# Routed tiles of one and of two experts, and two result banks for the whole shared tiles

## The chip, the cores and the metric

The kernel runs on one core of a Trainium2 chip. Its engines work side by side, each on its own list of instructions: PE (matmuls; PEld is its loading of weights), DVE, ACT and POOL (elementwise work; POOL also issues indirect DMAs) and SP (issues the other DMAs). They wait for each other by semaphores. The metric is the time of the device in microseconds, and lower is better.

## The reference

x has 8 batches of 1024 nodes with 128 features, in all 8192 tokens.

```python
def _L0_ffn_ref(x, Wr, W1s, b1s, W2s, b2s, W1p, b1p, W2p, b2p):
    B, S, D, F, E, K = (8, 1024, 128, 512, 8, 2)
    gelu = lambda t: jax.nn.gelu(t, approximate=False)
    shared = gelu(x @ W1s + b1s) @ W2s + b2s
    rw = jax.nn.softmax(x @ Wr, axis=-1)
    topw, topi = jax.lax.top_k(rw, K)
    topw = topw / jnp.sum(topw, axis=-1, keepdims=True)
    mask = jnp.sum(jax.nn.one_hot(topi, E, dtype=topw.dtype) * topw[..., None], axis=-2)
    h = gelu(jnp.einsum('bsd,edf->bsef', x, W1p) + b1p)
    priv = jnp.einsum('bsef,efd->bsed', h, W2p) + b2p
    routed = jnp.einsum('bsed,bse->bsd', priv, mask)
    return shared + routed
x = x + _L0_gnn_ref(_layernorm(x, axis=-1), adj, ...)
x = x + _L0_ffn_ref(_layernorm(x, axis=-1), ...)
```

The graph part (an aggregation over nodes, two layers, two batch norms) comes first. The change touches the second part alone.

## The kernel before

The graph part takes the first 200 us or so. Then come the shared tiles: 16 tiles (NT) of T = 512 tokens. For each, `rows_out(t)` (DVE) normalises, `pay_high` (ACT) and `pay_low` (DVE) cut the rows into two f16 parts, `rows_t(t)` (PE) transposes them into a bank, `turned(t)` (ACT) copies that out, `logits(t)` (PE) makes the router's products. `rows_t` uses banks 5 and 6 in turn. The first WHOLE = 6 tiles are whole: `shared_up(t)` (four chunks of three f16 matmuls), one gelu a chunk (`gelus_whole`), and `whole_down(t)` with f32 matmuls into bank 4. The other ten are parted: two gelus a chunk (`gelus_parted`), a low part on DVE (`shared_low`), and `parted_down` with three f16 passes into banks 4 and 5. `shared_out(t)` (DVE) adds the result and increments `ffn_out`; a down product waits for the `ffn_out` that frees its bank. Only bank 4 serves the whole tiles, so `whole_down(t)` waits for `shared_out(t - 1)`. `turn_back(t)` (PE) and `x2_steps` (DVE) bring in the last six tiles of the graph part's result.

After each half of eight tiles DVE chooses two experts for each token (`choose(s)`), ACT takes the exponential, PE counts the ranks (`ranks(s)`, into banks 6 and 7), DVE weighs and places (`weigh(s)`, `place(s)`). POOL then scatters the half's rows by indirect DMA, one block of 128 tokens each (`dispatch`), into the DRAM table `first_rows`, where each expert has a segment of RCAP rows. A block waits for its tile's `shared_out`. Between the first blocks POOL also computes inverse roots (`row_roots`), for which `rows_out` waits. After shared tile WHOLE, `make_tables` (DVE) works out for each routed tile its expert (`tile_e`) and first row (`tile_row`); the cut of the experts' bias (`cut_bias`) follows it.

The routed part has two phases, for each token's first and second expert. A phase has TILES = 39 tiles of TR = 256 rows, each of one expert; an expert's last tile is filled up with rows of another or with spare rows, and 39 is the most that eight experts can need. For tile i SP issues a transposing DMA into a ring of four (`turn_first`, `turn_second`) and a load of the rows into a ring of eight. PE does up(i + 2) and then the down product of i (`routed_up`, `routed_down`), ACT the gelus and a high part (`gelu_routed`, `high_first`), DVE the other parts and the weighted sum (`low_first`, `cut_second`, `weighted_sum`), and POOL scatters two blocks of 128 rows, into `second_rows` in the first phase (`pass_on`) and into the result in the second (`give_back`). ACT and DVE run loops of eight tiles with the rest written out; PE's list is written out in full. PE reads the experts of six tiles at a time into registers (`fetch`). The second phase starts when all rows of the first have been passed on.

The order on each engine is that in which the code is written: there is no scheduler.

## Time and profile before

| | us |
|---|---|
| median of 3 runs | 655.79 (655.79 to 656.97) |
| the profiled execution | 656.68 |
| its span, first to last instruction | 654.7 |
| PE busy | 536.6 (82%) |
| DVE busy | 434.9 (66%) |
| ACT busy | 348.5 (53%) |
| POOL busy | 313.9 (48%) |
| mean granted TensorE clock | 0.92 of full |

A row of a timeline has the start and the length in us, the engine, the line, the operation with output and input, and how many instructions were merged. In brackets stands the idle time of that engine ahead of it and what ended it. A start in the text is a time from the start of the span.

### The profile page before, as it was taken

The numbers are of one execution on the slowest core, as the hardware profiler recorded it, in microseconds if no ns is written. First come the engines' busy times: TensorE is split into PE (matmuls) and PEld (weight loads), VectorE is DVE, ScalarE is ACT, GpSimd is POOL, SyncE is SP. The second block draws the span as 40 slices with busy tenths as digits, with TensorE's granted clock in tenths as the row PEclk, the third lists the DMA queues.
The fourth block names the chain that finished last, engine by engine and source line by source line (L and its number), as shares of the span: only waits on it lengthen the run. The fifth ranks groups of instructions, "written<-read, shape, count | busy, mean of one in ns | idle before, by whom it ended". The sixth has DMA issues, their size and how long they took to land.

```text
span 654.7 us, 16865 instructions
## 1 busy us (share of the span) xinstructions
PE 536.6 (82%) x4899; PEld 388.4 (59%) x4899; DVE 434.9 (66%) x1057; ACT 348.5 (53%) x664; POOL 313.9 (48%) x284
## 2 busy tenths in 40 slices
PE   5939999997795596777879738999999399999991
PEld 3514344443333375565557627888888288898990
DVE  2977997544468969857866417677777077687780
ACT  4711132222674583374669526666676077676760
...
GB/s 257 315 152 19 47 146 142 243 17 128 176 0 1 1 2 25 75 56 28 50 305 103 105 86 205 228 198 187 223 228 154 44 128 134 139 126 127 141 90 0
DMA packets 100339, 79.10 MB, mean 121 GB/s; under 512 B 49258, under 2 KB 90659, under 8 KB 100275
## 3 DMA queue, kind: packets, MB, share of 16 engines
...
q14 instruction: 26, 0.20, 0.1%
HBM read 34.04 MB, written 36.72 MB: 108 GB/s over the span
## 4 chain that ended last, share of the span: by engine, by line
PE 52%; DVE 17%; issue 9%; DMA 6%; POOL 5%; ACT 5%; SPq 2%; ACTq 1%; POOLq 0%; DVEq 0%
PE bank L1191 13%; PE bank L1190 13%; PE bank L1192 12%; PE bank L1264 4%; PE bank L1234 3%; PE bank L1326 3%; DMA region<-first_rows 2%; POOL result L538 2%; POOL first_rows L521 2%; DVE st L777 1%; DVE region L758 1%; DMA second_rows<-store 1%; DVE st L915 1%; ACT region L698 1%; DVE store L820 1%
## 5 line engine op out<-in xcount | busy, mean ns | idle before, releaser
L1190 PE MATMUL bank<-region 128*128 (+3 forms) x1288 | 306.5, 261 | 45.7 <-DMA region<-first_rows 15.6
L1191 PE MATMUL bank<-region 128*128 (+3 forms) x1288 | 310.3, 262 | 0.1
L1192 PE MATMUL bank<-region 128*128 (+3 forms) x1288 | 309.4, 261 | 0.0
L698 ACT ACTIVATE region<-bank,vec 128x256 f32<-128x256 f32 x312 | 130.0, 471 | 102.7 <-PE bank L1192 72.8
L1190 PEld LDWEIGHTS bank<-region 128*128 128x128 f16 (+1 forms) x1288 | 127.9, 99 | 80.8 <-issue 53.3
L1136 DVE TENSOR_TENSOR region<-region 128x512 f16<-128x512 f32 x156 | 108.1, 693 | 86.4 <-ACT region L707 74.4
L1191 PEld LDWEIGHTS bank<-region 128*128 128x128 f16 (+1 forms) x1288 | 127.9, 99 | 29.8 <-issue 7.0
L1192 PEld LDWEIGHTS bank<-region 128*128 128x128 f16 (+1 forms) x1288 | 128.3, 100 | 28.7 <-issue 2.4
L529 POOL DMA_INDIRECT second_rows<-store x78 | 81.3, 1043 | 52.9 <-DVE store L1158 33.6
L538 POOL DMA_INDIRECT result<-store x78 | 81.5, 1046 | 49.2 <-DVE store L1158 26.7
L521 POOL DMA_INDIRECT first_rows<-store,idx x48 | 48.3, 1007 | 50.1 <-DVE store L1083 37.6
L582 ACT ACTIVATE region<-bank,vec 128x512 f32 (+1 forms) x32 | 21.9, 686 | 56.5 <-PE bank L1234 56.5
L653 ACT ACTIVATE region<-bank,vec 128x512 f32<-128x512 f32 x80 | 47.0, 721 | 7.1 <-DVE region L1078 7.0
L707 ACT ACTIVATE region<-region 128x512 f16<-128x512 f32 x78 | 49.4, 633 | 0.3 <-ACT region L698 0.2
L1158 DVE SCALAR_TENSOR_TENSOR store<-bank,store 128x128 f32<-128x128 f32 x156 | 47.0, 344 | 3.5 <-PE bank L1192 3.5
L461 POOL TENSOR_TENSOR rstd<-sm,mhalf 128x8 f32<-128x8 f32 (+1 forms) x12 | 25.0, 2092 | 44.7 <-DVE sm L772 44.7
L461 POOL TENSOR_TENSOR bna<-bnv,mhalf 128x2 f32<-128x2 f32 (+1 forms) x2 | 1.3, 640 | 84.4 <-DVE bnv L877 46.2
L1264 PE MATMUL bank<-store,w2t 128*128 128x512 f32 x64 | 31.9, 645 | 7.8 <-ACT store L608 7.0
L1078 DVE TENSOR_TENSOR region<-region 128x512 f16<-128x512 f32 x40 | 26.9, 688 | 15.5 <-ACT region L653 15.4
L1412 PE MATMUL bank<-region,ones 128*128 x156 | 34.3, 220 | 2.2 <-DVE store L1158 1.3
L521 POOL DMA_INDIRECT first_rows<-region,idx x16 | 16.3, 1022 | 38.6 <-DVE store L1035 34.2
L1147 DVE CAST region<-region 128x512 f16<-128x512 f32 x78 | 34.3, 440 | 0.0
...
## 6 DMA issues: line engine op xcount, KB each, us to landing
...
```

What stands on the lines that cost most here:

```text
L521: pool.indirect_dma_start(xs, bass.IndirectOffsetOnAxis(idx[:, blk:blk + 1], 0), pay[blk // PB][:, blk % PB * RW:(blk % PB + 1) * RW], Non ...
L529: pool.indirect_dma_start(xs2, bass.IndirectOffsetOnAxis(row[:, AT:AT + 1].bitcast(i32), 0), row, None, bounds_check=E * RCAP - 1, oob_is_ ...
L538: pool.indirect_dma_start(out, bass.IndirectOffsetOnAxis(row[:, WHO - D:WHO - D + 1].bitcast(i32), 0), row[:, 0:D], None, bounds_check=TOK ...
L653: ins = nc.scalar.activation(o[:, c * T:(c + 1) * T], bank[c][:, :], ACT.Gelu, bias=vec[:, VEC["b1s"][0] + c:VEC["b1s"][0] + c + 1], scale ...
L698: nc.scalar.activation(h32[:, 2 * T * u + c * TR:2 * T * u + (c + 1) * TR], bank[2 * u + c // 2][:, c % 2 * TR:(c % 2 + 1) * TR], ACT.Gelu ...
L707: nc.scalar.activation(hb_hi[r % RING4][:, 0:2 * TR], h32[:, 2 * T * u:2 * T * u + 2 * TR], ACT.Copy).then_inc(hi_a, 1)
L1136: tt(hb_lo[r % RING4][:, w], h32[:, 2 * T * (r % 2) + w.start:2 * T * (r % 2) + w.stop], hb_hi[r % RING4][:, w], ALU.subtract).then_inc(lo ...
L1158: ins = stt(y, bank[4 + r % RING4][:, j * D:(j + 1) * D], row[:, j, weight:weight + 1], y, ALU.mult, ALU.add)
L1190: mm(o, lh, rh, start=start, stop=False)
L1191: mm(o, lh, rl, start=False, stop=False)
L1192: return mm(o, ll, rh, start=False, stop=stop)
L1264: ins = mm(bank[u][:, :], w2t[:, w], hr[u][:, g * T:(g + 1) * T], start=g == 0, stop=g == HG - 1)
```

## The change

- A phase has 32 tiles of one expert (WHOLES) and four of two experts (MIXED), 36 in all. A mixed tile is two halves of 128 rows, each with an entry of its own in `tile_e` and `tile_row` (40 entries a phase). Its up products, gelus, transposes and loads are issued for each half; its bias and down products take the half's expert.
- An expert gets whole tiles for its full 256 rows and, where the rest is over 128 rows, one more. `make_tables` makes both sets of entries.
- WHOLE goes from 6 to 8. `whole_down(t)` writes bank 4 + t % 2 and waits for one `shared_out` less; `rows_t` has bank 6 alone.
- `shared_up(2)` stands ahead of `ranks(0)`, and `shared_up(6)` and `shared_up(7)` ahead of `ranks(1)`.
- `shared_out(2)` stands inside the x2 steps, ahead of tile 13.
- PE reads eight experts at a time.

The core of the diff:

```diff
-TILES = (TOK + E * (TR - 1)) // TR
+WHOLES = TOK // TR
+MIXED = E // 2
+TILES = WHOLES + MIXED
+ENTRIES = WHOLES + 2 * MIXED
-WHOLE = 6
+WHOLE = 8
-GROUP = 6
+GROUP = RING8
+        def parts_of(i):
+            return [i] if i < WHOLES else [WHOLES + 2 * (i - WHOLES) + j for j in range(RB)]
...
+            def turn(table, ph, i):
+                u, parts = i % RING4, parts_of(i)
+                size = TR // len(parts)
+                turned_rows = xt_ring[u].rearrange("p (s n) -> p s n", s=2)
+                for j, n in enumerate(parts):
+                    sp.dma_start_transpose(turned_rows[:, :, j * size:(j + 1) * size],
+                                           rows_of(table, ph * ENTRIES + n, size, slice(0, D)).bitcast(f16)).then_inc(xt_loaded[u], 16)
...
             turned(NT - 1)
+            gelus_whole(6)
+            gelus_whole(7)
             exponentials(1)
...
+                    for j, number in enumerate(numbers):
+                        e = experts.of(number)
+                        ins = nc.scalar.activation(h32[:, 2 * T * u + c * TR + j * size:2 * T * u + c * TR + (j + 1) * size],
+                                                   bank[2 * u + c // 2][:, c % 2 * TR + j * size:c % 2 * TR + (j + 1) * size], ACT.Gelu,
+                                                   bias=vec[:, ds(e * FC + VEC["b1p"][0] + c, 1)], scale=1.0 / WSCALE)
+                    ins.then_inc(gelu_done, 1)
...
+                for rows_, size in ((padded, TR), (halves, P)):
+                    sh = size.bit_length() - 1
+                    link(ts(small_i[:, :], count_of[:, :], float(P - 1), None, ALU.add))
...
+                sums_of(ends, padded)
+                over = pe(nine)
+                nc.vector.memset(over[:, :, 0:1], 0.0)
+                link(ts(over[:, :, 1:], pe(ends[:, :]), -float(TOK), 0.0, ALU.add, ALU.max))
+                link(tt(pe(left), over[:, :, 1:], over[:, :, 0:E], ALU.subtract))
+                link(tt(left, left, halves[:, :], ALU.add))
+                link(tt(left, left, padded[:, :], ALU.subtract))
+                link(tt(at_end, halves[:, :], left, ALU.subtract))
+                nc.vector.memset(over[:, :, E:], float(E * RCAP))
+                link(tt(over[:, :, 0:E], pe(at_end), pe(first_at[:, :]), ALU.add))
+                link(tt(pe(delta_half), over[:, :, 1:], over[:, :, 0:E], ALU.subtract))
+                link(tt(delta_half, delta_half, left, ALU.subtract))
+                sums_of(ends_half, left)
                 for k in range(PHASES):
+                    for first, n, last, step in ((0, WHOLES, ends, delta), (WHOLES, 2 * MIXED, ends_half, delta_half)):
+                        cmp = prod[:, 0:n * E].rearrange("p (t e) -> p t e", e=E)
...
-            x2_steps(AHEAD, NT)
-            shared_out(4, 2)
+            x2_steps(AHEAD, AHEAD + 3)
+            shared_out(2)
+            x2_steps(AHEAD + 3, NT)
...
             choose(1)
-            shared_out(4, 5)
+            shared_out(5)
             weigh(1)
             place(1)
+            shared_out(6)
+            shared_out(7)
             for c in range(FC):
                 shared_low(0, WHOLE, c)
             shared_step(0, WHOLE)
...
-                if t >= 2:
-                    pe.wait_ge(xt_out, t - 1)
-                o = bank[5 + t % 2][:, :].bitcast(f16)
+                if t:
+                    pe.wait_ge(xt_out, t)
+                o = bank[6][:, :].bitcast(f16)
...
-                    pe.wait_ge(ffn_out, t + RING)
+                    pe.wait_ge(ffn_out, t + 1)
                 for j in blocks:
-                    o = bank[4][:, j * D:(j + 1) * D]
+                    o = bank[4 + t % 2][:, j * D:(j + 1) * D]
...
+            shared_up(2)
             ranks(0)
-            shared_up(2)
...
             whole_down(5, (2, 3))
+            shared_up(6)
+            shared_up(7)
+            ranks(1)
+            whole_down(6)
+            whole_down(7)
             shared_up(WHOLE)
-            ranks(1)
             shared_up(WHOLE + 1)
-            pe.wait_ge(ffn_out, WHOLE + RING)
             parted_down(0, WHOLE)
...
+                    for j, e in enumerate(experts_of):
+                        l = (wall[:, ds(e * 2048 + W1S + c * P, P)], wall[:, ds(e * 2048 + W1L + c * P, P)])
+                        x_ = (xt_ring[r][:, j * size:(j + 1) * size], xt_ring[r][:, TR + j * size:TR + (j + 1) * size])
+                        at = c % 2 * TR + j * size
+                        ins = three_pass(bank[2 * u + c // 2][:, at:at + size], l, x_, True, True)
+                    ins.then_inc(up_done, 1)
```

Three places show how instructions stand on their engines. The first is ACT at the end of the second half of the rows, around the exponential (`wprep<-wprep 128x32`). Before:

```order
110 L643 ACTIVATE region<-bank,vec 128x512 [waits up_done] x2
111 L632 ACTIVATE region<-bank 128x2x512 [waits row_t]
112 L636 ACT_TABLE_LOAD
113 L636 ACTIVATE wprep<-wprep 128x32 [waits exp_in]
114 L684 UNCONDITIONAL_BRANCH
```

Of the change:

```order
110 L663 ACTIVATE region<-bank,vec 128x512 [waits up_done] x2
111 L652 ACTIVATE region<-bank 128x2x512 [waits row_t]
112 L663 ACTIVATE region<-bank,vec 128x512 [waits up_done,down_done]
113 L663 ACTIVATE region<-bank,vec 128x512 [waits up_done] x3
114 L663 ACTIVATE region<-bank,vec 128x512 [waits up_done,down_done]
115 L663 ACTIVATE region<-bank,vec 128x512 [waits up_done] x3
116 L656 ACT_TABLE_LOAD
117 L656 ACTIVATE wprep<-wprep 128x32 [waits exp_in]
118 L706 UNCONDITIONAL_BRANCH
```

The eight gelus of tiles 6 and 7 moved out of the loop (sixteen there) to a place ahead of the exponential.

The second is PE at `ranks(1)` (the three matmuls from `wprep`). Before, with up(6) ahead of it and up(7) behind:

```order
L1190 MATMUL bank3<-region2,region1 128x512 [waits gelu_done]
L1191 MATMUL bank3<-region2,region1 128x512
L1192 MATMUL bank3<-region2,region1 128x512
L1303 MATMUL bank6<-wprep,upto16 128x512 [waits oh_ready]
L1304 MATMUL bank6<-wprep,ones16 128x512
L1305 MATMUL bank7<-wprep,ones16 128x16
L1190 MATMUL bank0<-region2,region1 128x512 [waits gelu_done]
```

Of the change, with up(6) and up(7) ahead of it:

```order
L1245 MATMUL bank3<-region2,region1 128x512 [waits gelu_done]
L1246 MATMUL bank3<-region2,region1 128x512
L1247 MATMUL bank3<-region2,region1 128x512
L1358 MATMUL bank6<-wprep,upto16 128x512 [waits oh_ready]
L1359 MATMUL bank6<-wprep,ones16 128x512
L1360 MATMUL bank7<-wprep,ones16 128x16
L1379 MATMUL bank4<-gw1,ones16 128x128 [waits ffn_out,gelu_done]
L1381 MATMUL bank4<-region1,region2 128x128 x4
```

The product of f32 values for tile 6 now stands right behind the ranks.

The third is SP in the second phase, one tile near its end. Before:

```order
551 L374 TENSOR_LOAD tile_row [waits up_done]
552 L375 ISA
553 L397 DMA_TRANSPOSE region<-second_rows 128x2x256
554 L374 TENSOR_LOAD tile_row [waits added3]
555 L375 ISA
556 L405 DMA store<-second_rows 128x2x132
```

A mixed tile of the change:

```order
563 L384 TENSOR_LOAD tile_row [waits up_done]
564 L385 ISA
565 L395 DMA_TRANSPOSE region<-second_rows 128x2x128
566 L384 TENSOR_LOAD tile_row
567 L385 ISA
568 L395 DMA_TRANSPOSE region<-second_rows 128x2x128
569 L384 TENSOR_LOAD tile_row [waits added2]
570 L385 ISA
571 L406 DMA store<-second_rows 128x132
572 L384 TENSOR_LOAD tile_row
573 L385 ISA
574 L406 DMA store<-second_rows 128x132
```

Two transposes and two loads of half the size stand for one of each, and the number of address loads doubles.

## Rows read from the trace of the kernel before

**Rows 1.** Windows, second phase: start:end, length, busy us and instructions by engine, clock, DMA.

```profile
565.00:585.00 20.00, 19.76 (x266) 18.23 (x264) 15.15 (x35) 14.34 (x35) 13.03 (x14) 1.00 0.59 132
```

**Rows 2.** Timeline, DVE: weighted sums of the first and last tile of each phase.

```profile
396.74 0.60 DVE L1158 SCALAR_TENSOR_TENSOR store<-bank,store 128x128 f32<-128x128 f32 x2
...
510.56 0.61 DVE L1158 SCALAR_TENSOR_TENSOR store<-bank,store 128x128 f32<-128x128 f32 x2 [2.11 <-PE bank L1192]
...
531.11 0.60 DVE L1158 SCALAR_TENSOR_TENSOR store<-bank,store 128x128 f32<-128x128 f32 x2
...
640.26 0.61 DVE L1158 SCALAR_TENSOR_TENSOR store<-bank,store 128x128 f32<-128x128 f32 x2 [1.34 <-PE bank L1192]
```

**Rows 3.** Timeline, PE: neighbouring matmuls with 128 and with 256 columns.

```profile
322.74 0.22 PE L1190 MATMUL bank<-region 128*128 128x128 f16 x1
322.80 0.22 PE L1191 MATMUL bank<-region 128*128 128x128 f16 x1
...
391.10 0.27 PE L1190 MATMUL bank<-region 128*128 128x256 f16 x1
391.21 0.27 PE L1191 MATMUL bank<-region 128*128 128x256 f16 x1
```

**Rows 4.** Timeline, ACT gelus and a table load; SP's transposes and loads.

```profile
303.29 1.28 ACT L653 ACT_TABLE_LOAD   x1
304.59 4.73 ACT L653 ACTIVATE region<-bank,vec 128x512 f32<-128x512 f32 x8
...
517.88 6.14 SPq L397 DMA_TRANSPOSE region<-second_rows  x4
524.50 2.99 SPq L405 DMA_DIRECT2D store<-second_rows  x4
...
536.60 1.20 ACT L698 ACTIVATE region<-bank,vec 128x256 f32<-128x256 f32 x3 [1.71 <-DVE region L1136]
```

**Rows 5.** Timeline, several engines, rows and whole tiles of the front.

```profile
223.54 1.02 ACT L632 ACTIVATE region<-bank 128x1024 f16<-128x1024 f16 x1 [1.02 <-PE bank L1288]
224.07 1.04 PE L1288 MATMUL bank<-region 128*128 128x128 f16 x8 [0.65 <-DVE region L961]
...
269.84 0.22 PE L1324 MATMUL bank<-gw,ones 128*128 128x128 f16 x1 [4.13 <-DVE region L1083]
...
274.54 1.11 PE L1326 MATMUL bank<-region 128*128 128x128 f32 x8
274.96 3.09 POOL L461 TENSOR_TENSOR rstd<-sm,mhalf 128x16 f32<-128x16 f32 x1
275.48 0.61 PE L1288 MATMUL bank<-region,store 128*128 128x128 f16 x8
```

**Rows 6.** Timeline, DVE and PE: choose(1) and the ranks of the second half.

```profile
298.53 0.42 DVE L990 TENSOR_REDUCE wprep<-bank 128x32 f32<-128x256 f32 x1 [5.53 <-PE bank L1192]
...
306.86 0.39 PE L1303 MATMUL bank<-wprep,upto 128*128 128x512 f16 x1 [3.75 <-DVE wprep L1004]
```

**Rows 7.** Timeline, DVE: make_tables and the first low part behind the bias.

```profile
319.34 0.17 DVE L1044 TENSOR_SCALAR vrows<-vrows 128x16 int32<-128x16 f32 x1
319.55 0.18 DVE L1045 TENSOR_SCALAR vrows<-vrows 128x16 int32<-128x16 int32 x1
...
320.40 0.48 DVE L1059 TENSOR_TENSOR wprep<-tile_at,vrows 128x312 f32<-128x312 f32 x1
...
323.09 0.48 DVE L1059 TENSOR_TENSOR wprep<-tile_at,vrows 128x312 f32<-128x312 f32 x1
...
328.95 2.48 DVE L1078 TENSOR_TENSOR region<-region 128x512 f16<-128x512 f32 x4
```

**Rows 8.** Timeline, PE, DVE, POOL: from shared tile 8 to the last scatter.

```profile
331.49 0.29 PE L1335 MATMUL bank<-gw,ones 128*128 128x128 f16 x1 [4.93 <-DVE region L1078]
...
373.72 0.69 DVE L1083 SCALAR_TENSOR_TENSOR store<-bank,store 128x512 f32<-128x512 f32 x1 [2.57 <-PE bank L1192]
...
380.92 0.96 POOL L521 DMA_INDIRECT first_rows<-store,idx  x1 [0.30 <-issue]
```

207 lines of the change are left out of this document (108 added, 99 removed).

## The prediction

> **What bounds the kernel now.** I read the chain that ended last first: PE holds half of it, and it passes through DVE, POOL and DMA only in the stretches between the stages. So I then read the timelines at those stretches, engine by engine. The program has three regions that the change touches.
>
> Routed phases. In a stretch of the second phase PE is busy 19.76 of 20.00 us, DVE 15.15, ACT 14.34, POOL 13.03 [rows 1]: PE is the bound. DVE's weighted sum ends each tile. In the first phase it runs from 396.74 (tile 0) to 510.56 (tile 38), so 113.82 / 38 = 3.00 us a tile; in the second from 531.11 to 640.26, so 2.87 us a tile [rows 2]. Both phases have 39 tiles.
>
> The end of the shared tiles. POOL may scatter the last rows only when the last shared tiles have been added (out(15) on DVE at 373.72), and it ends at 380.92 + 0.96 = 381.9 us; each scatter takes 0.96 + 0.30 = 1.26 us [rows 8]. The routed phase waits for that end. So the second half of the front counts from choose(1), which I call C: 298.53 us [rows 6]. PE waited 3.75 us for its results before the products of the ranks, at 306.86, which is C + 8.3 [rows 6], and 4.93 us before the down products of shared tile 8, at 331.49, which is C + 33.0 [rows 8]. The second wait is DVE's: make_tables and the cut of the bias stand ahead of the low parts that PE needs [rows 7].
>
> The first half of the front. PE waits 4.13 us at 269.84 for shared_out(2), and the whole down product that follows delays rows_t(8) to 275.48 [rows 5].
>
> **Six routed tiles fewer.** Each phase goes from 39 to 36 tiles. By the two means: 3 x 3.00 + 3 x 2.87 = **17.6 us less**. The bound from below is POOL, which needs 2 x 1.26 = 2.5 us a tile [rows 8], so 15.2 us; from above 18 us, by the first phase's mean. Drain and start of a phase stay: nothing in them depends on the number of tiles.
>
> **Eight mixed tiles (four a phase).** PE: the up products become 24 with 128 columns for 12 with 256. Two matmuls with 128 columns start 0.06 us apart, two with 256 columns 0.11 apart [rows 3], so 24 x 0.055 = 1.3 us against 12 x 0.11 = 1.3 us, no cost. The Trainium skill, "TensorE: Matmul & The Clock Gate", Back-to-back issue gap, speaks against this: it gives about 81 ns for each pair of weight load and matmul at 128 columns. The up products would then be 24 x 0.081 = 1.9 us and the sum 8 x 0.6 = 5 us worse. The trace does not agree; every one of those matmuls has a weight load of its own and they still start 0.06 apart [rows 3].
>
> ACT: eight gelus with 128 columns in place of four with 256. Three with 256 took 1.20 us and eight with 512 took 4.73 us [rows 4], which is 0.40 and 0.59 each. The same slope gives about 0.30 for 128 (an estimate), so 8 x 0.30 + 0.5 for the high part = 2.9 us a tile. That is as long as the pace. I take 0.2 us for each of eight tiles, **1.6 us**; bounds 0 and 6.4 us, the latter if a half gelu costs as much as a whole one (8 x 0.40 + 0.5 = 3.7, that is 0.8 above the pace).
>
> SP: four transposes in a row took 6.14 us and four loads 2.99 us [rows 4], so 1.54 and 0.75 each with their address. A mixed tile has two of each: 4.6 us if a half transpose costs SP what a whole one does, 3.0 us if it costs half. SP is allowed to run four tiles ahead of PE, some 11 us, and needs part of that for the transfer itself. At 4.6 us it loses 1.7 us a tile and 7 in four tiles, about all of the lead; at 3.0 us nothing. I take **0.5 us** in all; the bound above, with no lead at all, is 8 x 1.7 = 14 us.
>
> **First half of the front.** rows_t loses its second bank: it now waits until ACT has turned the tile before. PE started rows_t(1) at 224.07 while ACT's copy of tile 0 ran from 223.54 to 224.56 [rows 5], so this one starts 0.5 us later, and the next one, in the stretch before the gelus fill ACT, some 0.3 more: **+0.8 us** at choose(0) (0 to 1.5). Later steps have ACT or PE late anyway. shared_up(2) ahead of ranks(0) costs nothing net: the products fill a wait, and place(0) cannot start before weigh(0) has ended. Then the wait of 4.13 us at whole_down(3) goes, since odd tiles have a bank of their own. What is late next is DVE: x2 sums, statistics and rows_out(8) come at about the same time as before, since shared_out(2) only moved ahead of work that it preceded. rows_t(8) may start some 2 to 3 us earlier. But POOL's power for rows 12 to 15 ran from 274.96 to 278.05 [rows 5] behind eight scatters and is itself 0.8 us later now; rows_out(12) waits for it, and pay_low(11) stands behind rows_out(12) on DVE. So I let 2.1 us of the gain survive: C moves by 0.8 - 2.1 = **-1.3 us** (-3 to +0.8).
>
> **From choose(1) to the last scatter.** After the change, with C as zero: PE issues up(6) from 1.8 and up(7) behind it, ACT's eight gelus end at about 7.9, the exponential waits for them (it stood ahead of them) and ends at 9.5, which delays weigh and place by 0.7 us; no one waits for these. The ranks still wait for choose, to 8.3, and whole_down(6) and (7) follow. One of a tile's four row blocks is a bias and four f32 matmuls, eight in the records: 1.11 us for these, which overlap their neighbours, and 1.0 us from block to block [rows 5]. So 4 us a tile: 8.9 to 16.9. up(8) follows, its first chunk at 17.6; the table load of 1.28 us and 16 gelus at 0.59 [rows 4] go to 28.3, the last low part and shared_out(8) to 29.6. make_tables starts there.
>
> Its cost: linked small operations start 0.21 apart, and the work for one phase took 323.09 - 320.40 = 2.69 us [rows 7]. The opening of small operations was 1.3 us and gets some thirteen more: 4.1 us. Each phase has 32 whole entries (256 elements, 2.3 us) and eight half ones (64 elements, seven or eight operations, 1.9 us). Together 4.1 + 2 x 4.2 = 12.5 us, against 6.7: **+5.9 us on DVE**. Nothing covers it, as PE waited 4.93 us there already. The bias takes 3.2 us (to 328.95 [rows 7]), four low parts 2.5 us: parted_down(10) starts at C + 47.9 where parted_down(8) started at C + 33.0. It is 14.9 us later and two tiles further; two tiles of the parted kind take 10.8 us (16 gelus and a table load). So **+4.1 us** at the last scatter relative to C. Bounds: 0, if PE comes to parted_down(10) late for a reason of its own and the tables hide behind it; +7, if the small operations start 0.31 apart and not 0.21.
>
> Clock: f32 products run at the lower level of the granted clock after PE's waits. The one at 269.84 was stretched so: its whole_down took 5.6 us in place of 4 [rows 5]. Two such products now stand right behind the wait for the ranks: **+0.8 us**, bounds 0 and 4.
>
> **Sum.** -17.6 + 1.6 + 0.5 - 1.3 + 4.1 + 0.8 = -11.9 us. The profiled execution took 656.68 us, of which the span is 654.7; the median of the runs shown is 655.79, 0.9 below it. 656.68 - 11.9 - 0.9 = **643.9 us**.
>
> **Rivals.**
> - The front does not lose: the waits for ranks and for shared_out that go are worth more than the tables. For it: PE idles in several places before C. Against: POOL's power and DVE's tables stand behind. It gives 4.9 less, 639.0 us.
> - The front loses more: low clock through both f32 tiles, or the 2.1 us held up by POOL. It gives 643.9 + 4 = 648 us or a little above.
> - Mixed tiles go at a pace of their own: SP's lead is used up after two of four, or ACT's short gelus cost as whole ones. 3 to 8 us more, about 650 us.
> - The saving does not come about: the phases are bound by the DMA of the rows and not by tiles on PE. Against it PE is busy for 19.76 of 20 us [rows 1]. The time would be that of before.
> - Slower: SP has no lead when the mixed tiles begin and a half transpose costs it as much as a whole one with an address load that waits each time. Each mixed tile then takes 2.1 us more of pace, 17 us for eight, and with the front's 4 us that is 656.7 - 17.6 + 17 + 4 - 0.9 = 659 us. It turns to slower from 1.8 us a mixed tile on.
>
> **How the numbers follow.** Forecast 0.50, with a range of its own from 641 to 647. No loss in the front 0.20, more loss in the front 0.15, mixed tiles at their own pace 0.08, no saving 0.03, slower 0.04. To leave out no more than 2 in 10 the range takes in the first three and the middle of the fourth, with the bounds of the tables and the clock: 637 to 651. A measurement of this kernel can tell about 0.2% from no change. Faster 0.93, same 0.03, slower 0.04.
>
> **What would show it.** In the changed profile: 35 intervals between weighted sums of tile 0 and tile 35 in each phase, 2.8 to 3.0 us each up to tile 31 and at most 0.5 more behind; transposes with half the columns whose issue time tells which of 4.6 and 3.0 us is right; PE's wait at whole_down(3) gone; rows_out(12) waiting for POOL; make_tables of 12 to 13 us and behind it a wait of PE of over 10 us; the last scatter 3 to 4 us later than 381.9. I am wrong if make_tables is short or covered, if the mixed tiles stretch over 4 us, or if PE waits for transposes at the end of a phase.

## The result: 0.8% faster, less than half of what was forecast

The changed kernel takes 0.9918 of the kernel before, with a 95% interval from 0.9901 to 0.9936: 650.6 us (median of 13 runs) beside 656.4 us (13 runs), so 5.8 us by the medians and 5.4 by the ratio. The forecast was 643.9 us, 11.9 us less than before, within 637 to 651. The sign and the range held; the sum did not: less than half of the gain came. The profiled execution of the changed kernel has a span of 650.1 us, that of the kernel before 654.7, so the two traces account for 4.6 us.

First the weighted sums of the changed kernel, on DVE, which answer to [rows 2] (start, us, engine, line; in brackets the idle time before and what ended it): tile 0, then tiles 29 to 33 and 35 of the first phase, tile 0 of the second, and its tiles 29 and 35.

```profile
400.84 0.60 DVE L1212 SCALAR_TENSOR_TENSOR store<-bank,store 128x128 f32<-128x128 f32 x2
...
487.85 0.60 DVE L1212 SCALAR_TENSOR_TENSOR store<-bank,store 128x128 f32<-128x128 f32 x2
491.57 0.60 DVE L1212 SCALAR_TENSOR_TENSOR store<-bank,store 128x128 f32<-128x128 f32 x2
...
496.76 0.60 DVE L1212 SCALAR_TENSOR_TENSOR store<-bank,store 128x128 f32<-128x128 f32 x2
...
501.58 0.60 DVE L1212 SCALAR_TENSOR_TENSOR store<-bank,store 128x128 f32<-128x128 f32 x2
...
507.51 0.61 DVE L1212 SCALAR_TENSOR_TENSOR store<-bank,store 128x128 f32<-128x128 f32 x2
...
512.37 0.61 DVE L1212 SCALAR_TENSOR_TENSOR store<-bank,store 128x128 f32<-128x128 f32 x2 [2.12 <-PE bank L1247]
...
530.81 0.60 DVE L1212 SCALAR_TENSOR_TENSOR store<-bank,store 128x128 f32<-128x128 f32 x2
...
614.96 0.60 DVE L1212 SCALAR_TENSOR_TENSOR store<-bank,store 128x128 f32<-128x128 f32 x2
...
638.81 0.61 DVE L1212 SCALAR_TENSOR_TENSOR store<-bank,store 128x128 f32<-128x128 f32 x2 [2.04 <-PE bank L1247]
```

The intervals behind tile 30 are 5.19, 4.82 and 5.93 us where whole tiles take 2.76. The first phase takes 111.5 us for 36 tiles, where it took 113.8 for 39 [rows 2].

Then the front, PE, POOL and DVE, answering to [rows 5, 6]: whole_down(3), rows_t(8), POOL's power for rows 12 to 15, rows_out(12), rows_t(11), choose(1).

```profile
268.13 0.23 PE L1379 MATMUL bank<-gw,ones 128*128 128x128 f16 x1 [0.34 <-ACT region L663]
...
273.97 0.61 PE L1343 MATMUL bank<-region,store 128*128 128x128 f16 x8 [1.66 <-issue]
...
276.48 3.09 POOL L481 TENSOR_TENSOR rstd<-sm,mhalf 128x16 f32<-128x16 f32 x1
...
279.60 1.28 DVE L978 TENSOR_SCALAR wprep<-store,mean,rstd 128x128 f32<-128x128 f32 x4 [1.63 <-POOL rstd L481]
...
281.37 0.62 PE L1343 MATMUL bank<-region,store 128*128 128x128 f16 x8 [2.44 <-DVE store L985]
...
297.87 0.42 DVE L1014 TENSOR_REDUCE wprep<-bank 128x32 f32<-128x256 f32 x1 [3.90 <-PE bank L1247]
```

And the stretch to the last scatter, DVE, PE and POOL, answering to [rows 7, 8]: the first and the last operation of make_tables, the low parts of shared tile 10, parted_down(10), shared_out(15), the last scatter.

```profile
327.53 0.17 DVE L1068 CAST vrows<-vrows 128x16 int32<-128x16 f32 x1
...
339.50 0.17 DVE L1117 TENSOR_TENSOR tile_row<-tile_f,tile_at 128x8 int32<-128x8 f32 x1
342.88 2.48 DVE L1129 TENSOR_TENSOR region<-region 128x512 f16<-128x512 f32 x4
...
345.41 0.29 PE L1390 MATMUL bank<-gw,ones 128*128 128x128 f16 x1 [11.80 <-DVE region L1129]
...
377.46 0.69 DVE L1134 SCALAR_TENSOR_TENSOR store<-bank,store 128x512 f32<-128x512 f32 x1 [2.57 <-PE bank L1247]
...
384.66 0.96 POOL L541 DMA_INDIRECT first_rows<-store,idx  x1 [0.30 <-issue]
```

The span then adds up like this, before to after:

- up to the weighted sum of tile 0: 396.74 to 400.84, +4.1 us;
- tile 0 to tile 29 of both phases: 89.93 + 87.06 to 87.01 + 84.15, -5.8 us, though none of these tiles is mixed;
- tile 29 to the last one: nine intervals, 23.89 + 22.09 us, became six, 24.52 + 23.85: +2.4 us;
- from the last weighted sum of the first phase to the first of the second: 20.55 to 18.44, -2.1 us;
- from the last weighted sum to the end: 14.4 to 11.3, -3.1 us.

Sum: -4.5 us. The forecast had +3.6 for the first line, -15.5 for the next two together, and 0 for the last two. The first is right within half a microsecond, and that close only by chance: in the profiled executions of five runs below whose front is the one before, unchanged, the weighted sum of tile 0 stands anywhere from 397.9 to 400.0 us, and in six with the changed front from 399.8 to 401.8. By the means of all of them (398.4 and 401.1) the front costs 2.7 us. The miss is in the phases, and it is larger than the 6 us that the total shows: something else paid part of it back.

### The profile page after: what moved, and what is told of

The parts are those of the page before. It is cut to its first block, busy times and chain, and to the rows that moved or that the text cites. A ratio compares the mean times of both kernels' runs of the same rounds, so it can differ in the third digit from the quotient of the medians.

```text
span 650.1 us, 16316 instructions
## 1 busy us (share of the span) xinstructions
PE 536.2 (82%) x4735; PEld 380.4 (59%) x4735; DVE 421.9 (65%) x1050; ACT 335.7 (52%) x657; POOL 302.4 (47%) x273
## 4 chain that ended last, share of the span: by engine, by line
PE 41%; DVE 18%; SPq 11%; issue 10%; POOL 8%; DMA 6%; ACT 5%; ACTq 1%; POOLq 0%; DVEq 0%
PE bank L1245 9%; PE bank L1246 9%; PE bank L1247 8%; SPq L395 5%; PE bank L1319 5%; POOL first_rows L541 4%; PE bank L1289 3%; PE bank L1381 3%; SPq L384 3%; DMA region<-first_rows 2%; POOL second_rows L549 2%; POOL result L558 2%; DVE st L801 1%; ACT region L673 1%; DVE region L782 1%
## 5 line engine op out<-in xcount | busy, mean ns | idle before, releaser
L1245 PE MATMUL bank<-region 128*128 (+3 forms) x1216 | 293.9, 262 | 43.7 <-DMA region<-first_rows 16.0
L1246 PE MATMUL bank<-region 128*128 (+3 forms) x1216 | 296.4, 261 | 0.2
L1247 PE MATMUL bank<-region 128*128 (+3 forms) x1216 | 295.2, 260 | 0.0
L722 ACT ACTIVATE region<-bank,vec 128x256 f32<-128x256 f32 (+1 forms) x320 | 125.1, 449 | 103.0 <-PE bank L1247 81.0
L1245 PEld LDWEIGHTS bank<-region 128*128 128x128 f16 (+1 forms) x1216 | 120.2, 99 | 81.9 <-issue 49.3
L1190 DVE TENSOR_TENSOR region<-region 128x512 f16<-128x512 f32 x144 | 99.8, 693 | 90.8 <-ACT region L731 81.7
L1246 PEld LDWEIGHTS bank<-region 128*128 128x128 f16 (+1 forms) x1216 | 120.4, 99 | 32.3 <-issue 6.7
L1247 PEld LDWEIGHTS bank<-region 128*128 128x128 f16 (+1 forms) x1216 | 120.8, 99 | 29.2 <-issue 1.8
L549 POOL DMA_INDIRECT second_rows<-store x72 | 75.3, 1047 | 55.3 <-DVE store L1212 37.0
L558 POOL DMA_INDIRECT result<-store x72 | 74.3, 1032 | 52.2 <-DVE store L1212 33.0
L481 POOL TENSOR_TENSOR rstd<-sm,mhalf 128x8 f32<-128x8 f32 (+1 forms) x12 | 25.0, 2092 | 44.2 <-DVE sm L796 44.2
L731 ACT ACTIVATE region<-region 128x512 f16<-128x512 f32 x72 | 45.4, 631 | 0.1
L673 ACT ACTIVATE region<-bank,vec 128x512 f32<-128x512 f32 x64 | 37.5, 726 | 11.3 <-DVE region L1129 11.2
L1381 PE MATMUL bank<-region 128*128 128x128 f32 x256 | 36.1, 297 | 0.0
L1381 PEld LDWEIGHTS bank<-region 128*128 128x128 f32 x256 | 33.7, 205 | 0.8
```

The lines of the kernel that those rows point to most:

```text
L549: pool.indirect_dma_start(xs2, bass.IndirectOffsetOnAxis(row[:, AT:AT + 1].bitcast(i32), 0), row, None, bounds_check=E * RCAP - 1, oob_is_ ...
L558: pool.indirect_dma_start(out, bass.IndirectOffsetOnAxis(row[:, WHO - D:WHO - D + 1].bitcast(i32), 0), row[:, 0:D], None, bounds_check=TOK ...
L673: ins = nc.scalar.activation(o[:, c * T:(c + 1) * T], bank[c][:, :], ACT.Gelu, bias=vec[:, VEC["b1s"][0] + c:VEC["b1s"][0] + c + 1], scale ...
L722: ins = nc.scalar.activation(h32[:, 2 * T * u + c * TR + j * size:2 * T * u + c * TR + (j + 1) * size], bank[2 * u + c // 2][:, c % 2 * TR ...
L731: nc.scalar.activation(hb_hi[r % RING4][:, 0:2 * TR], h32[:, 2 * T * u:2 * T * u + 2 * TR], ACT.Copy).then_inc(hi_a, 1)
L1190: tt(hb_lo[r % RING4][:, w], h32[:, 2 * T * (r % 2) + w.start:2 * T * (r % 2) + w.stop], hb_hi[r % RING4][:, w], ALU.subtract).then_inc(lo ...
```

## The experiments

Every ratio is to the kernel before, measured beside it. "Tail of a phase" means the time from the weighted sum of tile 29 to that of tile 35, 24.52 and 23.85 us in the changed kernel.

**SP's queue.** The suspect was that SP cannot issue two transposes, two loads and their four addresses in one tile's time. These are SP's issues (SPq) around the first mixed tile and PE's first up product of the next ones in the changed kernel, [rows 4] in the kernel before:

```profile
477.77 1.20 SPq L395 DMA_TRANSPOSE region<-first_rows  x1
479.46 0.38 SPq L403 DMA_DIRECT2D store<-first_rows  x1
480.36 3.19 SPq L395 DMA_TRANSPOSE region<-first_rows  x2
484.06 1.19 SPq L406 DMA_DIRECT2D store<-first_rows  x2
485.95 2.82 SPq L395 DMA_TRANSPOSE region<-first_rows  x2
489.27 1.25 SPq L406 DMA_DIRECT2D store<-first_rows  x2
491.00 3.10 SPq L395 DMA_TRANSPOSE region<-first_rows  x2
...
490.93 0.23 PE L1245 MATMUL bank<-region 128*128 128x128 f16 x1 [0.30 <-DMA region<-first_rows]
...
496.19 0.23 PE L1245 MATMUL bank<-region 128*128 128x128 f16 x1 [0.83 <-DMA region<-first_rows]
```

A transpose of 256 rows stands at 1.20 us, two of 128 rows at 2.8 to 3.2 us with an address between them: a half costs what a whole one costs. From 480.36 to 485.95 is 5.6 us, to 491.00 another 5.05, where whole tiles go at under 3. The prediction had 4.6 for this case. Four runs take this apart. The first moves the loads:

```
-            for i in range(RING4, TILES):
+            for i in range(RING4, WHOLES):
                 turn_first(i)
                 load_first(i)
+            at_the_end(turn_first, load_first)
```

Here at_the_end issues turn(i) and load(i - 2) for the four mixed tiles, and the last two loads behind them.

> The changed kernel with one thing moved: in the last four tiles of each phase SP issues the transposes of mixed tile i first and the two loads of tile i two tiles later (the last two tiles' loads at the end). Nothing is added or left out. Theory (SP's issue of two transposes, two loads and four addresses, 5.0 to 5.6 us a mixed tile, sets the pace of these tiles): the transposes alone take SP 2 x 1.2 + 2 x 0.3 = 3.0 us a tile, so PE's waits of 0.6 to 0.9 us for DMA before the up products of mixed tiles shrink, the last six intervals of weighted sums fall from 24.5 and 23.9 us to about 18 to 20, and of these 4 to 6 us a phase some 2 are taken back where POOL's backlog returns: 8 us faster than the changed kernel, 642 to 643 (bounds 638 and 647). Rival one, PE's or ACT's half forms set the pace: no change, 650.6 +- 1. Rival two, the data path of the half transposes (their transfer, not their issue) sets it: 0 to 3 us faster.

Measured: 0.9865 (0.9846 to 0.9884), 647.6 us; 3.5 us better than the changed kernel, not 8. The tails fell to 21.8 and 21.1 us, PE has no wait for DMA any more in them, and SP issued six half transposes in a row in 9.67 us:

```profile
480.63 9.67 SPq L395 DMA_TRANSPOSE region<-first_rows  x6
```

The second fills a mixed tile by one transpose:

```
-                u, parts = i % RING4, parts_of(i)
+                u, parts = i % RING4, [i % WHOLES]
```

> The changed kernel, but each mixed tile is filled by one transpose of 256 rows, of tile 0 to 3 of the phase, in place of two transposes of 128 rows of its own; its two loads stay, and PE and ACT compute it as before in two halves. What the mixed tiles compute is thus not the reference's: their input rows are those of tiles 0 to 3. SP's work falls by one transpose of 1.2 us and one address of 0.35 for each mixed tile, to about 3.7 us, and the same 256 rows are moved by one transfer. Theory (SP's issue sets the pace): 1.5 us less for each of eight mixed tiles, of which those behind the lead count; last six intervals of weighted sums from 24.5 and 23.9 us to 18 to 20 us, and 6 to 9 us faster in all, 642 to 645. Rival one, PE's or ACT's half forms: no change, 650.6 +- 1. Rival two, the transfer: it moves the same bytes, so 0 to 3 us faster.

Measured: 0.9834 (0.9815 to 0.9853), 645.1 us, tails 21.7 and 20.6 us. Both runs that ease SP stop at the same tail, with no wait for DMA left: a second limit stands close behind.

The third leaves SP alone and gives PE and ACT one expert and whole forms:

```
-                ... for n in parts_of(i)]
+                ... for n in parts_of(i)[:1]]
-                    act_tile(ph, i, i % RING8, [n - WHOLES for n in parts_of(i)])
+                    act_tile(ph, i, i % RING8, [parts_of(i)[0] - WHOLES])
```

> The changed kernel, but PE and ACT compute each mixed tile as a whole one: twelve up products with 256 columns and four gelus with 256 columns, all with the expert of the first half (the second half's expert is left out, so its rows are computed with the other's weights). SP's transposes, loads and addresses stay as in the changed kernel. Theory (SP's issue sets the pace): no change, 650 +- 1.5 us, and the last six intervals of weighted sums stay within 1 us of 24.5 and 23.9. Rival one (the half forms of PE or ACT set the pace): those intervals fall to about 15 to 17 us, and the kernel is 10 us or more faster, 640 us or below.

Measured: 0.9869 (0.9844 to 0.9894), 648.3 us, tails 23.3 and 20.0 us. PE now waits for DMA up to 2.95 and 3.11 us ahead of a mixed tile's products:

```profile
491.14 0.28 PE L1245 MATMUL bank<-region 128*128 128x256 f16 x1 [1.71 <-DMA region<-first_rows]
497.54 0.39 PE L1245 MATMUL bank<-region 128*128 128x256 f16 x1 [2.95 <-DMA region<-first_rows]
...
623.19 0.39 PE L1245 MATMUL bank<-region 128*128 128x256 f16 x1 [3.11 <-DMA region<-second_rows]
```

Easing PE and ACT alone brings 5.1 us in the tails and the rest turns into waits for SP's transposes. That is neither of the two expectations: SP is not the only cause, and PE is not either.

The fourth puts the cost by itself into the kernel before, 78 times:

```
-                sp.dma_start_transpose(xt_ring[u]..., rows_of(xs, i, ...))
+                for j in range(RB):
+                    sp.dma_start_transpose(both[:, :, j * P:(j + 1) * P],
+                                           table[ds(first + j * P, P), 0:D].bitcast(f16))
```

> The kernel before, with one thing changed: each of its 78 tiles is transposed by two transposes of 128 rows one behind the other in place of one of 256, from one address; loads stay whole. Theory (a half transpose costs SP's queue what a whole one costs, 1.2 us): SP needs 2.55 to 2.8 + 1.2 to 1.3 = 3.8 to 4.1 us a tile in place of a pace of 2.9 to 3.0, so every tile takes 0.9 to 1.1 us longer: 75 to 85 us slower in all, and the span of PE's waits is for DMA before the up products. Rival, a half transpose costs half: SP needs no more than before, no change within 3 us. Rival two, only the transfer is slow: PE waits grow in landing time but the lead of four tiles hides it, under 10 us.

Measured, in one run: 745.3 us beside 655.8, 89.6 us slower. Both phases run at 4.0 to 4.1 us a tile, the pace at which SP issues (two half transposes in 2.5 us, the load, two addresses):

```profile
484.27 2.52 SPq L384 DMA_TRANSPOSE region<-first_rows  x2
487.30 0.38 SPq L397 DMA_DIRECT2D store<-first_rows  x1
488.15 2.51 SPq L384 DMA_TRANSPOSE region<-first_rows  x2
...
484.39 0.28 PE L1195 MATMUL bank<-region 128*128 128x256 f16 x1 [1.39 <-DMA region<-first_rows]
```

That settles SP's price: a transpose of 128 rows is 1.2 us of SP's queue, as one of 256 is. The Trainium skill, "Perfetto Trace Analysis", section Optimizing DMA Performance, names this case: an issuing engine whose sequencer track is solid DMA slices is bound by generating descriptors, not by moving data. Here the trace agrees: of the 3.88 us from one tile's transposes to the next, SP spends 2.90 on issuing DMAs and the rest on addresses; the same 256 rows moved by one transpose cost half the issue time (1.20 us, in the rows of the changed kernel above).

**PE's products.** With SP eased a mixed tile still took 3.5 to 4.1 us, and the last one ahead of PE's last up products 5.1 to 5.9. Its 24 up products took 1.84 to 2.33 us (one_turn) in place of 1.3. Four more runs:

The first joins the three edits above on the changed kernel: loads moved, one transpose, whole forms with one expert.

> The changed kernel with both suspected costs of the mixed tiles taken away: each is filled by one transpose of 256 rows (of tile 0 to 3 of the phase) with its two loads two tiles later, and PE and ACT compute it with the whole forms (twelve up products and four gelus with 256 columns) and the first half's expert alone. So the mixed tiles do not compute the reference's rows; everything else is kept. Where SP alone was eased the last six intervals of weighted sums still took 21.7 and 20.6 us with no wait of PE for DMA, and where PE alone was eased 26.1 and 22.7 with waits up to 3.1 us. Theory (two limits in series: SP at 5.3 us a mixed tile, behind it PE at 3.8 because 24 up products with 128 columns took 1.84 to 2.33 us where twelve with 256 take 1.31): both gone, the last six intervals take 15 to 18 us, the time is 635 to 640 us. Rival, a third limit (loads' landing, POOL, the order of tables): those intervals stay at 20 to 22 us, 644 to 648 us.

Measured: 0.9681 (0.9654 to 0.9707), 636.0 us, tails 14.0 and 13.5 us. (The tails of 26.1 and 22.7 us quoted in this expectation for the run with whole products count one tile too many; they are 23.3 and 20.0.) No third limit shows. The mixed form thus costs 24.52 + 23.85 - 14.01 - 13.51 = 20.9 us in the tails, of which 5 are paid back at the phase change and at the end, since POOL's backlog has gone by then (in the changed kernel POOL idles 2.56 and 3.67 us for DVE between the scatters of the last mixed tiles of the first phase): 15.5 us in the time.

The second cuts the up products of every tile of the kernel before:

```
-                    three_pass(bank..., l, x_, True, True)
+                    for j in range(RB):
+                        ins = three_pass(bank[2 * u + c // 2][:, at:at + P], l,
+                                         tuple(h[:, w] for h in x_), True, True)
```

> The kernel before, with one thing changed: in all 78 routed tiles the twelve up products with 256 columns are issued as 24 with 128 columns, same expert and data, one half behind the other. Nothing is left out. Theory (PE starts matmuls with 128 columns 0.056 apart only for a while behind ones with 256, and some 0.08 apart in a long row of them): a tile's 50 matmuls take 50 x 0.078 = 3.9 us in place of 12 x 0.109 + 26 x 0.057 = 2.8, so 1.1 us a tile and 70 to 90 us in all. If only the up products are slower (24 x 0.08 = 1.9 in place of 1.3), 45 to 55 us. Rival, the prediction's term (0.055 apart in any row): no change, within 3 us.

Measured, in one run: 658.4 us beside 657.1, no difference. The theory that narrow products are slow in a long row fell: 50 of them stand 0.056 us apart, for both phases. This is PE in that run, the start of an up part:

```profile
470.02 0.22 PE L1190 MATMUL bank<-region 128*128 128x128 f16 x1
470.08 0.22 PE L1191 MATMUL bank<-region 128*128 128x128 f16 x1
470.13 0.22 PE L1192 MATMUL bank<-region 128*128 128x128 f16 x1
470.19 0.22 PE L1190 MATMUL bank<-region 128*128 128x128 f16 x1
```

So the prediction's row was read rightly, and something else in the mixed tiles was not in it. The built program shows what: a weight whose address comes from an expert's register has an address instruction ahead of it on PE. A whole tile has 17 of them (the second half of the down products uses the first half's), a mixed tile with two experts 36. The traces bear the count out: PE's queue holds 1578 instructions of that kind in all in the kernel before (some belong to the front) and 3060 in the run below, 19 more for each of its 78 tiles. This is a piece of PE's order, down products of the run half_ups_addr below (ISA is the address instruction):

```
L1190 ISA
L1190 MATMUL bank<-region 128x128
L1191 ISA
L1191 MATMUL bank<-region 128x128
L1192 MATMUL bank<-region 128x128
```

That run's edit, on the kernel before; e_of holds two registers with the same expert:

```
+                    for j in range(RB):
+                        e = e_of[j]
+                        l = (wall[:, ds(e * 2048 + W1S + c * P, P)], ...
```

> The kernel before, with all 78 routed tiles in the form of the mixed ones on PE alone: 24 up products with 128 columns, and the second half's weights (up and down) addressed through a register of its own, which holds the same expert. Nothing is left out, and transposes, loads and gelus stay as they were. With 24 products and one set of addresses the time had not moved (658.35 us). In the built program a tile has 36 address instructions of PE here, where the kernel before and that run have 17. Theory (PE's instruction supply: its address instructions cost about 0.08 us each and are hidden only while the matmuls take longer than matmuls and addresses take to supply): a tile takes 3.8 us in place of 2.8, 80 to 90 us slower in all, 735 to 750 us, and PE's matmuls stand 0.25 us apart for every three. Rival (the mixed tiles' slow products have to do with the experts' weights, or with the end of a phase): no change, 656 to 660 us.

Measured, in one run: 830.4 us beside 655.5, 175 us slower, twice what was expected. A tile takes 5.0 us, and three products stand 0.25 us apart:

```profile
486.32 0.23 PE L1190 MATMUL bank<-region 128*128 128x128 f16 x1
486.39 0.22 PE L1191 MATMUL bank<-region 128*128 128x128 f16 x1
486.45 0.23 PE L1192 MATMUL bank<-region 128*128 128x128 f16 x1
486.57 0.23 PE L1190 MATMUL bank<-region 128*128 128x128 f16 x1
```

The differences to the run before it are the 19 address instructions a tile and the experts read twice, which leaves PE idle for 1.8 to 3.4 us at each of twelve double reads. Between the reads a tile takes 5.0 us in place of 2.8, so the address instructions cost 2.2 us a tile once they are not covered. Why mixed tiles in the changed kernel take less, mostly 3.5 to 4.1 us with SP eased, was not tested. It may be that the whole tiles ahead of them, whose products have 256 columns, let PE's queue run ahead; that is a guess.

The same cause taken out of the changed kernel, with the loads moved:

```
-                    for j, e in enumerate(experts_of):
-                        l = (wall[:, ds(e * 2048 + W1S + c * P, P)], ...
+                    l = (wall[:, ds(e * 2048 + W1S + c * P, P)], ...
+                    for j in range(n):
```

> The changed kernel with the mixed tiles' loads issued two tiles later, and PE taking the first half's expert for both halves of a mixed tile with one set of addresses, still as 24 up products with 128 columns. The second half's expert is left out of the products (its gelus keep their bias). SP issues all its half transposes and loads, ACT its half gelus. Theory (address instructions, 36 in place of 17, hold PE to 3.8 us a mixed tile once SP is eased): up products at 0.056 apart in the mixed tiles, the last six intervals fall from 21.8 and 21.1 us to 16 to 19, and 4 to 8 us are saved against the 647.6 of the run with the loads moved alone: 640 to 643 us. Since SP still takes 3.0 us for two transposes, a part may stay as a wait for DMA. Rival (128 columns or the gelus as such are slow there): no change, 647 to 648 us.

Measured: 0.9837 (0.9799 to 0.9875), 645.2 us, tails 16.2 and 16.8 us, where the loads alone gave 21.8 and 21.1. In the mixed tiles the 24 products took 1.34 us, 0.056 apart. The tails are where they were expected, 9.8 us shorter together, but the time fell by some 2 us only, which the two intervals do not tell from nothing. The phase change and the end took 6.8 us back: 22.5 and 13.7 us, where the loads alone had 18.2 and 11.3. And PE now waits for SP's half transposes, up to 2.68 us:

```profile
621.73 0.23 PE L1255 MATMUL bank<-region 128*128 128x128 f16 x1 [2.68 <-DMA region<-second_rows]
```

So with the loads moved PE's addresses and SP's transposes stand close behind each other, and only the run without either, and without the half gelus (0.9681), has the time.

**The front.**

```
+            cut_bias(b2p_raw, b2p_hi, b2p_cut, b2p_full)
             choose(1)
             ...
             make_tables()
-            cut_bias(b2p_raw, b2p_hi, b2p_cut, b2p_full)
```

> The changed kernel with the cut of the routed bias (four DVE operations, 3.2 us, between make_tables and the low parts of shared tile 10) moved to just ahead of choose(1), where DVE stood idle for 3.90 us. Nothing is left out. Theory (what stands between shared_out(8) and the low parts of tile 10 on DVE is the path to the last scatter): PE's wait before parted_down(10) shrinks by 3.2 us and the last scatter and every weighted sum come 3 us earlier: 647.5 us (646 to 649). Rival, that stretch is bound by something else (ACT's gelus, PE): no change, 650.6, or the cut delays choose(1) and the gain is lost.

Measured: 0.9875 (0.9842 to 0.9908), 648.3 us. choose(1) came 0.9 us earlier rather than later, and the last scatter ended at 381.3 us in place of 385.6; counted from choose(1) that is 3.4 us less, near the 3.2 of the bias.

```
             shared_out(6)
+            some_tables(3.0)
             shared_out(7)
+            some_tables(2.6)
+            for n in range(2 * FC):
+                shared_low(n // FC, WHOLE + n // FC, n % FC)
+                some_tables(0.4)
+            shared_out(WHOLE)
+            some_tables(20.0)
-            make_tables()
```

> The changed kernel with make_tables' same operations spread: 3.0 us of them behind shared_out(6), 2.6 behind shared_out(7), 0.4 behind each of the eight low parts of tiles 8 and 9 (where DVE waited 0.46 each time for ACT), the rest behind shared_out(8). Nothing is left out. Theory (12.1 us of tables uncovered on the path to the last scatter, of which the change added 5.4): 8 to 9 us are covered, parted_down(10) starts that much earlier, and the kernel takes 642 to 644 us. Rival, once DVE is out of the way PE or ACT is late next within 2 us: 648 us. The prediction's bound of 0 for the tables would hold if nothing changed at all.

Measured: 0.9733 (0.9704 to 0.9761), 639.9 us. PE's wait for the low parts of tile 10 shrank from 11.80 us to 1.74, and the last scatter came 8.7 us earlier although choose(1) came 1.3 later, 10.0 us less from one to the other:

```profile
337.21 0.23 PE L1420 MATMUL bank<-gw,ones 128*128 128x128 f16 x1 [1.74 <-DVE region L1149]
...
375.92 0.96 POOL L541 DMA_INDIRECT first_rows<-store,idx  x1 [0.30 <-issue]
```

```
-WHOLE = 8
+WHOLE = 6
-            shared_up(6)
-            shared_up(7)
-            ranks(1)
-            whole_down(6)
-            whole_down(7)
             shared_up(WHOLE)
+            ranks(1)
...
-                o = bank[6][:, :].bitcast(f16)
+                o = bank[5 + t % 2][:, :].bitcast(f16)
```

> The routed part of the change alone: 32 whole and four mixed tiles a phase with make_tables in its new form, but the front as before (two banks for rows_t, one for the whole down products, six tiles of the whole kind, ranks and the exponential where they stood). Theory (the front's other edits give 0.7 us at choose(1) and PE two tiles less of the parted kind, and the tables cost 5.4): make_tables of 12 us stands in front of parted_down(8) with nothing to cover it, so the last scatter comes 5 to 6 us later than before at 387, and the routed phases take what they do in the changed kernel: 651 to 654 us, that is 0 to 3 us slower than the changed kernel. Rival (the front's edits cost time by themselves): 645 to 648 us.

Measured: 0.9940 (0.9917 to 0.9962), 652.5 us, tails 25.4 and 22.8 us, the weighted sum of tile 0 at 402.8. The front's own edits are worth 1.4 us by the ratios, whose intervals overlap, and 2.0 by tile 0 in one trace each, against the 12 us of tables that they stand beside.

**What paid for the mixed tiles.** They cost 15.5 us net, the six tiles that they save are worth some 17 to 18, and the front loses 3 to 4: that is about nothing, and yet the kernel was 5.4 us faster. Left was the 5.8 us between tile 0 and tile 29. One number had changed there, the count of experts that PE reads into its registers at once:

```
-GROUP = 6
+GROUP = RING8
```

> The kernel before with one number changed: PE reads the tiles' experts into its registers for eight tiles at a time in place of six, as the change does without the prediction saying so; 10 reads in place of 13. Nothing is left out. Theory (each read of PE's registers costs the whole tiles around it 1 to 2 us, and eight falls together with the loops of ACT and DVE): from the weighted sum of tile 0 to that of tile 29 the phases take 87 and 84 to 85 us in place of 89.9 and 87.1, and the kernel is 4 to 7 us faster, 649 to 652 beside 655.8. Rival (the faster whole tiles of the changed kernel come from something else, as transposes and loads, or from chance in one profiled execution): no change, within 1.5 us.

Measured: 0.9904 (0.9873 to 0.9935), 650.8 us; tile 0 to 29 in 85.9 and 85.0 us. That number alone gives what the whole change gives.

The same number put back in the changed kernel:

```
-GROUP = RING8
+GROUP = 6
```

> The changed kernel with that number put back: PE reads the experts of six entries at a time in place of eight, 14 reads in place of 10. Nothing is left out. Theory (reads cost 1 to 2 us each): tile 0 to tile 29 takes 89 to 90 and 87 us in place of 87.0 and 84.2, and the kernel is 4 to 7 us slower than the changed kernel, 655 to 657, so that the change without it is no gain. Rival: no change, 650 to 651 us.

Measured: 1.0023 (1.0001 to 1.0045), 657.9 us; tile 0 to 29 in 88.9 and 87.2 us. (PE picks its registers by the tile's number within the phase, so with six entries at a time the second phase uses other tiles' experts in its products and does not compute the reference's rows; the products are as many and as large. Its trace has 15 reads, not 14.) Without it the change is no gain.

And further, on the kernel before:

```
-GROUP = 6
+GROUP = 13
```

> The kernel before with the experts read into PE's registers for thirteen tiles at a time in place of six: 6 reads in place of 13. Nothing is left out. With eight at a time (10 reads) it had stood at 0.9904 of the kernel before, 6 us less for three reads. Theory A (each read costs some 2 us, whatever it reads): seven reads fewer give 12 to 14 us, 643 us. Theory B (the cost grows with the registers read): no change against the kernel before, 655 to 657. Theory C (what counts is that the reads fall together with the loops of eight tiles of ACT and DVE): 13 does not, so 652 to 657.

Measured: 1.0083 (1.0054 to 1.0112), 662.1 us, slower than before. Between the reads most tiles go at 2.76 us, but the second read of thirteen leaves a hole of 3.36 us on PE, and the clock is at its lower level behind it (0.58 of full speed as a mean over 4 us: matmuls 0.31 to 0.42 us long for 0.22 to 0.27). PE and a window of group_thirteen (busy us by engine, then the clock):

```profile
440.00 0.22 PE L1192 MATMUL bank<-region 128*128 x1
443.58 0.28 PE L1190 MATMUL bank<-region 128*128 128x256 f16 x1 [3.36 <-issue]
...
443.50:447.50 4.00, 3.92 (x30) 3.43 (x31) 0.32 (x1) 2.20 (x5) 1.67 (x2) 0.58 1.06 280
```

The read itself stands on the queue of PE's weight loads. These are the reads of the kernel before, of group_eight, of group_thirteen in its first phase from 395 us on and around 537 us, and of the run with twenty below (count; shortest, median and longest in ns; first and last start):

```profile
L1424 PEldq TENSOR_LOAD <-tile_e x13: 820/1342/1852, 368.6 to 612.1; - x13
L1424 PEldq TENSOR_LOAD <-tile_e x10: 597/656/817, 372.0 to 602.6; - x10
L1424 PEldq TENSOR_LOAD <-tile_e x3: 3127/3810/3862, 398.7 to 481.2; - x3
L1424 PEldq TENSOR_LOAD <-tile_e x1: 1100/1100/1100, 537.1 to 537.1; - x1
L1528 PEldq TENSOR_LOAD <-tile_e x4: 1364/1470/1762, 358.6 to 509.3; - x4
```

So neither of A and B as written: a read of eight is shorter than one of six, and one of twenty shorter than most of thirteen. What divides them is where they start in `tile_e`. Reads that start at a multiple of four entries take 0.82 to 1.34 us for six entries (before, group_six), 0.59 to 1.03 for eight (after, group_eight), 1.10 and 1.31 for thirteen, 1.36 to 1.76 for twenty; the others take 1.47 to 1.86 us for six and 3.13 to 3.86 for thirteen. With eight and with twenty every read starts so, with six every second one, with thirteen the first and the one at entry 52, which begins at 537.1 us and leaves a hole of 0.31 us. The four long reads of thirteen leave 2.54, 3.36, 3.37 and 2.82 us; three of them lie in the first phase, which takes 117.7 us where the second takes 107.2. PE's idle time just behind the reads in the phases adds up to 8.6 us before and to 1.6 with eight (each with one wait of over 1 us in it that the profile puts down to DMA), enough for the whole gain, so C is not needed for it. No run moved the start alone with everything else kept: that the start is the cause is read from these traces, not tested.

**Together.**

The edits of loads_later, bias_early and tables_spread in one kernel:

> The changed kernel with three moves and nothing left out: the mixed tiles' loads two tiles later, the bias cut ahead of choose(1), make_tables spread over DVE's gaps. Alone they stood at 0.9865, 0.9875 and 0.9733 of the kernel before, where the changed kernel stood at 0.9918. Theory (they act on different places, so their gains add up: 0.0053 + 0.0043 + 0.0185): 0.9637 of the kernel before, 633 us (630 to 637). Rival, the bias cut and the tables take the same gap, so that the second adds nothing: 0.968, 635 to 636 us. Rival, a later start of the phases was covering other waits: 638 us or more.

Measured: 0.9653 (0.9628 to 0.9677), 632.7 us. The gains add up nearly in full: 0.9637 was the sum. The last scatter ends at 372.6 us, 13.0 earlier than in the changed kernel.

```profile
371.62 0.96 POOL L551 DMA_INDIRECT first_rows<-store,idx  x1 [0.30 <-issue]
```

```
-GROUP = RING8
+GROUP = 20
```

> The changed kernel with the loads moved, the bias cut early and the tables spread, which stood at 0.9653, and with the experts read for twenty entries at a time, 4 reads in place of 10. Nothing is left out. Theory A (a read costs 2 us): 8 to 12 us less, 621 to 625 us. Theory B or C (registers, or the fall together with the loops of eight): 631 to 635 us.

Measured: 0.9630 (0.9584 to 0.9677), 629.8 us; no difference to the run above that its interval can tell. Its reads all start at a multiple of four, as those of eight do.

```
-WHOLES = TOK // TR
-MIXED = E // 2
+WHOLES = (TOK + E * (TR - 1)) // TR
+MIXED = 0
```

> The changed kernel's front, with the bias cut early and the tables spread, but the routed phases as before: 39 whole tiles each, no mixed ones, make_tables in its old, shorter form (spread in the same places), experts read eight at a time. Nothing is left out. It tells what the mixed tiles are worth once the other things are done: the run with all three moves and 32 + 4 tiles took 632.7 us, 0.9653. Theory (six tiles fewer are worth 17, the mixed ones cost some 15 gross of which the later loads took 5, and the front gives back what the tables take since they are covered): this one is 4 to 8 us slower, 637 to 641 us, 0.972 to 0.978. Rival (the mixed tiles still eat all that they save): 632 to 634 us.

Measured: 0.9740 (0.9711 to 0.9769), 638.5 us. With the front covered, 32 whole and four mixed tiles are worth 5.7 us over 39 whole ones (0.9653 to 0.9740). In the change as made, with the longer make_tables that they need uncovered, they were worth nothing.

## Why the prediction was right in the front and wrong in the phases

- *Six routed tiles fewer, -17.6 us.* About right in kind: nine intervals behind tile 29 took 45.98 us before, six whole ones 27.5 in the run with both costs off, 18.5 less; 16.6 less than the 44.2 us of group_eight, which reads the experts as that run does. But the means 3.00 and 2.87 us, from which it was worked out, hid that a whole tile takes 2.76 and the rest are stalls, many of them at the reads of the experts. The change of GROUP stood in the diff and in no term of the sum. It is worth 6.3 us (0.9904).
- *SP, 0.5 us.* **The step that failed first.** The two cases for a half transpose, 4.6 us a tile and 3.0, were the right question, and the bound of 14 us held the answer, but the value was taken next to zero on the ground that 7 us of loss meets 11 us of lead. What the runs showed: a half transpose costs 1.2 us like a whole one, the loads and addresses make it 5.0 to 5.6 us a tile, and the lead was 5.8 us (the first half transpose of tile 32 at 480.36, its first product at 486.17) with the transfer in it, used up after the first mixed tile: PE waits for the transposes of the next ones, 0.30 and 0.83 us in the first phase and 0.64 to 0.69 three times in the second.
- *PE, 0 us.* **The step that failed second.** The pitch of 0.056 us was right, also in a long row (the run with all up products in halves), and so it was right not to go by the Trainium skill's 81 ns there ("TensorE: Matmul & The Clock Gate", Back-to-back issue gap). But the products were counted and not what stands between them: 19 more address instructions a mixed tile, 1.2 us a tile in the tails here (9.8 us for eight) and 2.2 in a steady row. Taken away alone they brought no time clear of noise, since SP's transposes come next; SP, PE and ACT together cost 20.9 us in the tails and 15.5 in the time, where the sum had 0.5 + 0 + 1.6. The rival "mixed tiles at a pace of their own", 0.08, is the case that came in kind, but it named SP or ACT, never PE, and priced it at 3 to 8 us; that its 650 us is the time measured is luck.
- *ACT, +1.6 us.* In the first phase of the changed kernel the half gelus held no one: ACT itself waited 1.2 to 3.2 us for PE ahead of those of each mixed tile, and six took 1.66 us, 0.28 each, near the 0.30 of the estimate. The tails of the one-address run are 5.5 us over both costs off, with SP's half transposes and the half gelus in them; PE's waits for DMA there add up to 4.1, so little is left for the gelus, which no run took away alone.
- *Phase change and end.* Taken at 0 on the ground that nothing in them depends on the number of tiles. They depend on how far POOL is behind: 5.2 us came back, as the slow tiles let POOL catch up. With the mixed cost off they were 21.1 and 13.6 us again.
- *First half of the front, -1.3 us.* choose(1) came at 297.87, 0.7 us earlier. One trace each cannot tell so little: with the front of before it stands at 298.5 to 302.4 us in seven traces, with the changed front at 297.9 to 298.7 in seven, 1.8 less by the means. The mechanism was as told: the wait of 4.13 us gone, rows_t(8) 1.5 us earlier, rows_out(12) waiting 1.63 us for POOL's power.
- *choose(1) to the last scatter, +4.1 us, and the clock, +0.8.* make_tables took 12.1 us (12.5 foretold), parted_down(10) began at choose(1) + 47.5 (47.9), PE waited 11.80 us for it, and the last scatter ended at 385.6, 3.7 us later than before; relative to choose(1) 4.4 later. The clock's 0.8 us did not come: it stayed at full speed from 286 to 337 us, through both f32 products behind the ranks.
- *Rivals.* "The front does not lose" had 0.20 and was refuted by make_tables alone. "No saving" had 0.03 for a reason (DMA of the rows) that no trace bears out; the routed parts did save nothing net, for another one.

The total came out inside the range by luck, since two misses of opposite sign met: some 19 us of mixed cost too little in the tails, and against it 6 us of cheaper reads and 5 us of given-back time not seen.
